# Two masked attentions of a fused decoder: value products on four column quarters, scores of the second on 64-row strips

## The edit

In both attentions the value products swap operands: the values, placed by head into 32-column blocks (zeros elsewhere), are the stationary operand on one quarter of the array's columns, and the turned unit of 128 columns moves. Blocks of ones (`member`) take the sums of the exponentials in the same way into the other half of the bank. The result comes out turned, so the transposes of the quotient go. The copy of the products is ScalarE's, the reciprocal of the spread sums (256 columns) VectorE's, the product and the split into high and low parts GpSimd's. Scores are issued two units at a time into four banks. In the second attention the queries are kept in two masked sets instead of four, and a unit's scores use 64 rows of the array; two neighbouring units use different halves.

First attention (cut):

```diff
-        va = sb("va", [P, 2, H0, DK0 + 1])
+        va, member = sb("va", [P, 2, H0, 2 * DK0]), sb("member", [P, 2, 2 * DK0])
-        ring_s = Ring(banks[0:2], ...)
-        ring_o = Ring(banks[2:4], pv_done, sem("o_freed"), range(4))
+        ring_s = Ring(banks[0:4], ...)
+        ring_o = Ring(banks[6:8], pv_done, sem("o_freed"), range(4))
+        PRODUCTS, LAG, DEEP, GIVEN = NU // 2, 2, 4, 4
...
+        def divide_and_split(pool, it, q):
+            pool.wait_ge(ring_o.freed, nth(it, 4, q, 2))
+            pool.wait_ge(o_lo, nth(it, 4, q - 1, 2))
...
+            den = sums[:, q % 2, 2 * P:]
+            nc.gpsimd.tensor_tensor(attn, sums[:, q % 2, 0:2 * P], den, ALU.mult).then_inc(divided, 1)
...
+            nc.gpsimd.tensor_copy(oh[:, part, toks], src).then_inc(divided, 1)
...
+            nc.gpsimd.tensor_tensor(ol[:, part, toks], src, oh[:, part, toks].bitcast(F32), ALU.subtract).then_inc(o_lo, 1)
...
+                    def copy_sums(q):
+                        act.wait_ge(pv_done, nth(it, PRODUCTS, PRODUCTS // 4 * (q + 1) - 1, GIVEN))
+                        act.wait_ge(o_lo, nth(it, 4, q - 2, 2))
+                        nc.scalar.activation(sums[:, q % 2, 0:2 * P], ring_o.tiles[q % 2][:, 0:2 * P], ACT.Copy).then_inc(copied, 1)
...
-                    def divide(q):
-                        dve.wait_ge(pv_done, nth(it, NU, 4 * q + 3, 2))
-                        o = ring_o.tiles[q % 2][:, 0:16 * (DK0 + 1)].rearrange("p (h d) -> p h d", d=DK0 + 1)
-                        link(nc.vector.reciprocal(rden[:, :], o[:, :, DK0]))
-                        nc.vector.tensor_tensor(attn[...], o[:, :, 0:DK0], rden[...], ALU.mult)
+                    def invert(q):
+                        dve.wait_ge(copied, nth(it, 4, q))
+                        nc.vector.reciprocal(sums[:, q % 2, 2 * P:], ring_o.tiles[q % 2][:, 2 * P:]).then_inc(ring_o.freed, 1)
...
+                    def values(p):
+                        j, e = divmod(p, KT)
...
+                        for m in range(2):
+                            for kind in range(2):
+                                for strip in range(4):
+                                    r, h = strip // 2, 2 * (strip % 2) + m
+                                    place = kind * 2 * P + (e % 2) * P
+                                    ins = nc.tensor.matmul(
+                                        bank[32 * strip:32 * strip + 32, place:place + P],
+                                        member[:, m] if kind else va[:, j, 8 * e + 4 * r + h],
+                                        probsT[:, (2 * p + r) % DEEP, h * P:(h + 1) * P],
+                                        start=p % 2 == 0 and m == 0 and kind == 0, stop=True, skip_group_check=True)
+                        ins.then_inc(pv_done, 1)
+                    for k in range(NU // 2 + LAG):
+                        i = 2 * k
+                        if i < NU:
+                            ring_s.to_fill(pe, it, i + 1)
+                            scores(i)
+                            scores(i + 1)
+                        if 2 <= i <= NU:
+                            turn(i - 2)
+                        if k >= LAG:
+                            values(k - LAG)
+                        if 2 <= i <= NU:
+                            turn(i - 1)
...
-                            for h in range(4):
-                                c0 = (4 * (u % 4) + h) * (DK0 + 1)
-                                ins = nc.tensor.matmul(bank_o[:, c0:c0 + DK0 + 1],
-                                                       probsT[:, n % 2, h * P:(h + 1) * P], va[:, j, 4 * u + h],
-                                                       start=True, stop=True)
...
-                    for j in range(2):
-                        ring_o.wait_taken(pe, it, 2 * j + 1)
-                        transposes(attn[:, j], ring_v, it, ("attn", j))
```

Second attention, what differs:

```diff
-        qz, kT = sb("qz", [P, CH1, KT, 2 * P]), sb("kT", [P, KT, 2 * P])
+        qz, kT = sb("qz", [P, 2, KT, 2 * P]), sb("kT", [P, KT, 2 * P])
+        TURN = (0, 2, 1, 3)
+        PRODUCTS, LAG, DEEP, GIVEN = NU // 2, 3, 8, 4
...
-                            nc.tensor.matmul(bank[:, :].rearrange("p (h k) -> p h k", h=M1),
-                                             qz[:, r, e, j * P:(j + 1) * P], km[:, :, e, j * P:(j + 1) * P],
+                        e, r = u // CH1, TURN.index(u % CH1)
+                        rows, toks = slice(64 * (r // 2), 64 * (r // 2) + 64), slice(j * P, (j + 1) * P)
+                        nc.tensor.matmul(ring_s.value(it, i)[1][:, :].rearrange("p (h k) -> p h k", h=M1),
+                                         qz[rows, r % 2, e, toks], km[rows, :, e, toks], start=True, stop=True)\
+                            .then_inc(ring_s.filled, 1)
...
+                        for m in (2 * half, 2 * half + 1):
+                            for kind in range(2):
+                                for r in range(CH1):
+                                    place = kind * 2 * P + (e % 2) * P
+                                    ins = nc.tensor.matmul(
+                                        bank[EH * r:EH * r + EH, place:place + P],
+                                        member[:, m] if kind else va[:, j, e * CH1 + r, m],
+                                        probsT[:, (4 * quad + TURN[r]) % DEEP, m * P:(m + 1) * P],
+                                        start=p % 4 == 0 and m == 0 and kind == 0, stop=True, skip_group_check=True)
```

More of the change, by code:

```diff
@@ L307, in attention0 @@
         x_in, res_in = sem("x_in"), sem("res_in")
-        x_hi, attn_hi, km_ready = sem("x_hi"), sem("attn_hi"), sem("km")
+        x_hi, km_ready = sem("x_hi"), sem("km")
         probs_ready, pv_done, chain = sem("probs"), sem("pv"), sem("chain")
         pair = lambda *names: [(n, j) for n in names for j in range(2)]
-        ring_s = Ring(banks[0:2], sem("s_filled"), sem("s_freed"), list(range(NU)) + pair("x"), pair("x"))
-        ring_o = Ring(banks[2:4], pv_done, sem("o_freed"), range(4))
+        SPARE, SKIPPED = 2, 2
@@ L314, in attention0 @@
+        ring_s = Ring(banks[0:4], sem("s_filled"), sem("s_freed"), list(range(NU)) + pair("x", "out"),
+                      list(range(SPARE)) + pair("x"))
+        ring_o = Ring(banks[6:8], pv_done, sem("o_freed"), range(4))
+        divided, copied, o_lo = sem("divided"), sem("copied"), sem("o_lo")
+        STEPS = 2
+        PRODUCTS, LAG, DEEP, GIVEN = NU // 2, 2, 4, 4
         ring_a = Ring(banks[4:6], sem("a_filled"), sem("a_freed"), list(range(NU)) + pair("k", "q", "v"),
                       pair("k", "q", "v"))
-        ring_v = Ring(banks[6:8], sem("v_filled"), sem("v_freed"), pair("attn", "out"))
@@ L317, in attention0, with run @@
-        LINKS = NU + 4
-        def run(eng, enter, project, attend):
+        LINKS = NU
+        def run(eng, enter, project, attend, last_enter=lambda: None, last_project=lambda: None):
             with eng.Fori(0, PAIRS - 1) as it:
                 attend(it, lambda: enter(it, it + 1), lambda: project(it, it + 1))
-            attend(PAIRS - 1, lambda: None, lambda: None)
+            attend(PAIRS - 1, last_enter, last_project)
+        out_at = len(ring_s.uses) - 2
+        def divide_and_split(pool, it, q):
+            j, part = q // 2, slice(2 * (q % 2), 2 * (q % 2) + 2)
+            toks = slice(j * P, (j + 1) * P)
+            pool.wait_ge(ring_o.freed, nth(it, 4, q, 2))
+            pool.wait_ge(o_lo, nth(it, 4, q - 1, 2))
+            carry(pool)
+            den = sums[:, q % 2, 2 * P:]
+            carry(pool)
+            nc.gpsimd.tensor_tensor(attn, sums[:, q % 2, 0:2 * P], den, ALU.mult).then_inc(divided, 1)
+            pool.wait_ge(divided, nth(it, 4 * STEPS, STEPS * q + STEPS - 2))
+            pool.wait_ge(ring_s.filled, nth(it, len(ring_s.uses), out_at + j, len(ring_s.first) - len(ring_s.uses)))
+            carry(pool)
+            src = attn.rearrange("p (e n) -> p e n", e=2)
+            nc.gpsimd.tensor_copy(oh[:, part, toks], src).then_inc(divided, 1)
+            pool.wait_ge(divided, nth(it, 4 * STEPS, STEPS * q + STEPS - 1))
+            carry(pool)
+            nc.gpsimd.tensor_tensor(ol[:, part, toks], src, oh[:, part, toks].bitcast(F32), ALU.subtract).then_inc(o_lo, 1)
@@ L347, in _ @@
             def _(pool):
+                nc.gpsimd.memset(va[:, :, :, :], 0.0).then_inc(set_up, 1)
                 nc.gpsimd.memset(qz[:, :, :, :], 0.0).then_inc(set_up, 1)
-                nc.gpsimd.memset(va[:, :, :, DK0:], 1.0).then_inc(set_up, 1)
+                nc.gpsimd.memset(member[:, :, :], 0.0).then_inc(set_up, 1)
+                pool.wait_ge(set_up, 3)
+                nc.gpsimd.memset(bass.AP(member, 0, [[4 * DK0, P], [3 * DK0, 2], [1, DK0]]), 1.0).then_inc(set_up, 1)
+                for it in range(PAIRS):
+                    for q in range(4):
+                        divide_and_split(pool, it, q)
             @block.scalar
@@ L391, in attend @@
                                 .then_inc(probs_ready, 1)
```

(153 more changed lines are left out.)

97 lines of the change are left out of this document (30 added, 67 removed).

## The computation

```python
q, k, v = (proj(w_q), proj(w_k), proj(w_v))
scores = jnp.einsum('bhqd,bhkd->bhqk', q, k) / jnp.sqrt(jnp.float32(D_K))
attn = jax.nn.softmax(scores, axis=-1)
out = jnp.einsum('bhqk,bhkd->bhqd', attn, v)
out = out.transpose(0, 2, 1, 3).reshape(B, S, HIDDEN)
return jnp.einsum('bse,oe->bso', out, w_o)
```

## The kernel as it stood

| quantity | value |
|---|---|
| median of 3 runs | 2347.25 us (2346.87 to 2349.13) |
| profiled execution, its own time | 2350.0 us |
| its span | 2348.3 us |
| mean granted TensorE clock | 0.972 |
| PE / DVE / ACT / POOL busy | 94 / 68 / 51 / 37% of the span |
| 57 to 330 us: PE / DVE / ACT busy, clock | 244.4 / 153.9 / 110.8 us, 0.94 |
| 1990 to 2280 us (second attention): PE / DVE / ACT busy, clock | 278.4 / 174.0 / 144.5 us, 0.99 |
| second attention, one peak reduction / one subtraction (DVE) | 687 / 691 ns |
| second attention, one exponential / one copy of the turned unit (ACT) | 630 / 595 ns |

### Profiler output for the unedited kernel

How to read it: one execution, slowest core, us unless ns; L and a number is a source line. 1 busy time by engine, 2 the same in 40 slices (tenths; PEclk the granted TensorE clock), 3 DMA queues, 4 the chain that set the end, 5 groups by cost and what they waited for, 6 DMA issues and landing times. The chain is left out here.

```text
span 2348.3 us, 40167 instructions
## 1 busy us (share of the span) xinstructions
PE 2218.0 (94%) x12992; PEld 1786.1 (76%) x12992; DVE 1599.1 (68%) x2358; ACT 1188.1 (51%) x1703; POOL 880.2 (37%) x583
## 2 busy tenths in 40 slices
PE   7999877999999999999999999999997799999987
PEld 6777666778878878878878877878876678777766
DVE  5445666886686686687687687687685665656567
ACT  4444423574574574574474475475473255545541
POOL 0000012484484484485385385385284100000001
PEclk9999888999999999999999999999998899999988
DMA  3000011111011011011011011011010200010000
GB/s 126 9 18 0 20 39 64 51 55 37 28 55 37 28 55 37 28 55 37 28 55 37 27 53 39 19 53 39 15 52 1 94 1 10 0 40 0 1 1 37
DMA packets 39422, 80.96 MB, mean 34 GB/s; under 512 B 8713, under 2 KB 10377, under 8 KB 39369
## 3 DMA queue, kind: packets, MB, share of 16 engines
q1 hardware_dynamic: 39288, 80.01, 10.1%
q0 software_dynamic: 80, 0.26, 0.0%
HBM read 77.37 MB, written 2.88 MB: 34 GB/s over the span
## 5 line engine op out<-in xcount | busy, mean ns | idle before, releaser
L1308 DVE SCALAR_TENSOR_TENSOR m_conv<-m_x,m_par,m_conv 128x508 f32<-128x508 f32 (+2 forms) x384 | 283.7, 739 | 26.0 <-ACT m_conv L1176 3.9
L1394 DVE TENSOR_TENSOR m_decay<-m_decay,m_cb 128x1024 f32<-128x1024 f32 x128 | 226.3, 1768 | 69.7 <-ACT m_decay L1252 69.7
L1149 POOL TENSOR_TENSOR m_yg<-m_yg,m_gate 128x512 f32 (+1 forms) x128 | 220.5, 1723 | 127.8 <-DVE m_yg L1413 86.0
L222 PE MATMUL m_x<-m_x_high,m_wih 128*128 128x512 f32 x512 | 221.0, 432 | 4.4 <-DVE m_conv L1308 4.4
L1422 DVE TENSOR_TENSOR m_ygl<-m_yg,m_ygh 128x512 fp32r<-128x512 f32 x128 | 88.9, 695 | 180.7 <-ACT m_ygh L1169 179.9
L1252 ACT ACTIVATE m_decay<-m_decay 128x1024 f32<-128x1024 f32 x128 | 135.9, 1062 | 144.6 <-DVE m_decay L1403 139.1
L1122 POOL TENSOR_TENSOR m_wil<-m_raw_in,m_wih 128x1024 fp32r<-128x1024 f32 x64 | 206.6, 3228 | 0.0
L222 PE MATMUL m_y<-m_woh,m_ygh 128*128 128x512 f32 x512 | 202.7, 396 | 2.0 <-DVE m_ygl L1422 1.4
L1169 ACT ACTIVATE m_ygh<-m_yg 128x512 fp32r<-128x512 f32 x128 | 80.5, 629 | 241.8 <-PE m_y L222 233.1
L222 PE MATMUL m_x<-m_x_high,m_wil 128*128 128x512 f32 x512 | 201.6, 394 | 0.0
L222 PE MATMUL m_x<-m_x_low,m_wih 128*128 128x512 f32 x512 | 200.2, 391 | 0.0
(11 more groups left out here) (369 smaller groups left out, 5396.2 us busy)
## 6 DMA issues: line engine op xcount, KB each, us to landing
m_raw_in<-in_w_chunks SPq DMA_DIRECT2D x64, 512.0 KB, 3.3
m_raw_out<-in_w_out SPq DMA_DIRECT2D x64, 256.0 KB, 3.5
a_raw<-in_w_attn SPq DMA_DIRECT2D x4, 1024.0 KB, 9.5
m_raw_bc<-in_w_bc SPq DMA_DIRECT2D x8, 512.0 KB, 4.5
a_xin<-in_x SPq DMA_DIRECT2D x4, 512.0 KB, 3.5
res<-in_x SPq DMA_DIRECT2D x1, 2048.0 KB, 17.5
l_cin<-in_ctx SPq DMA_DIRECT2D x8, 256.0 KB, 2.6
m_diff_s<-cs_parts SPq DMA_DIRECT2D x128, 6.0 KB
```

The source lines that it names most:

```text
L222: ins = nc.tensor.matmul(out, a, b, start=first and k == 0 and m == 0, stop=last and k == n - 1 and m == 2)
L1149: nc.gpsimd.tensor_tensor(y, y, gate[:, i, half], ALU.mult).then_inc(gated, 1)
L1308: ins = nc.vector.scalar_tensor_tensor(out=acc[:, :, d:], in0=bank[:, :, :P - d], scalar=taps(TAPS - 1 - d), in1=acc[:, :, d:], op0=ALU.mu ...
L1394: nc.vector.tensor_tensor(decay[:, half], decay[:, half], cb[:, 4 * half:4 * half + 4, :].rearrange("p b l -> p (b l)").unsqueeze(1) .to_b ...
```

## Timing with the edit

The edit saved 3.9% of the run time.

| | median | runs |
|---|---|---|
| before | 2347.06 us | 4, 2346.32 to 2349.13 |
| after | 2256.39 us | 4, 2255.66 to 2257.94 |

The ratio is 0.9613, with a 95% interval of 0.9597 to 0.9630: 90.7 us less. The mean granted clock is the same in both profiled executions (0.972 and 0.973), so the clock does not explain the difference.

The account below looks back on a forecast made before the run. The prediction took TensorE to bound the first attention (1.86 us a unit) and VectorE the second (1.60). Savings of 12 + 63 + 15 - 8 = 82 us gave 2265 us, range 2232 to 2308.

Parts of the forecast that it names:

- TensorE bounds both attentions and saves by parallel quarters: Middle of both attentions: TensorE never waits, 2.19 us a unit; value products on four quarters take 0.53 us instead of 0.82.
- The estimate of 0.033 us a pass on quarters: New value products, both attentions: 32 passes for two units, four at once, 0.033 us each, estimated from column halves.
- The reciprocal of 256 columns takes 1.75 us: VectorE, per quarter: about 1.75 us at 6 ns a column; 0.44 a unit in the first attention, 0.22 in the second.
- In the second attention TensorE needs 1.43 us a unit and VectorE, at 1.60, sets the pace: Second attention: TensorE 0.47 + 0.43 + 0.53 = 1.43 us, VectorE 1.38 + 0.22 = 1.60; with bubbles 1.70.
- The units save 12 + 63 = 75 us: Units of both attentions: 64 in the first save 12 us, 128 in the second save 63 us.
- The allowances for idle gaps: Bubbles added to a unit: first attention from TensorE's 1.86 to 2.0 us, second from VectorE's 1.60 to 1.70.
- The work between the pairs gets 15 us shorter and the two ends 8 us longer: Quotient's transposes and split waits go, 15 us; at each attention's last pair copy, reciprocal, GpSimd passes lie bare, 8 in all.
- The strongest way to the other side: Value products: quarters don't overlap, 0.107 us a pass, 1.7 us a unit; time near 2440 us; chance of slower 0.06.

## Afterwards

### Why the prediction was right, and where its steps missed

The main cause is that the four column quarters of TensorE's array work at the same time. Before the change TensorE set the pace in the middle of both attentions, at 2.19 us for a unit of four heads; after it a unit takes 1.875 us in the first and 1.62 in the second (a turn of TensorE's order, two units, takes 3.75 and 3.25). With the same products in another order, one quarter after the other, the kernel took 2374.6 us instead of 2256.4, more than the 2347.1 before the change. The change in operand order, the narrow weight loads and the work moved to other engines are in that kernel too, so with most of the overlap gone they lose. The second cause is the pair of score products side by side on 64 rows each: with full rows the kernel took 2273.3 us, so beside the packed value products it is worth 16.9 of the 90.7 us.

Point by point:

- *TensorE bounds both attentions and saves by parallel quarters.* Right. The sign and the size of this came from older products in the same trace: on column halves they cost 0.062 us each. The prediction set this against the 0.277 us that one lasts, which says little: full-width passes of the same length start 0.107 us apart in the same trace. That 0.107 is what the 0.062 has to be set against, and it bears the step out. The estimate of 0.033 us a pass on quarters met 1.01/32 = 0.032. The Trainium skill, page "TensorEngine Tiling (Array Packing)", section "Key Properties", says that different tiles can load and multiply in parallel. The trace agrees: 0.027 us a pass with alternating quarters against 0.11 within one.
- *The reciprocal of 256 columns takes 1.75 us*, carried on from 16 and 32 columns at 6 ns a column. It took 1.751 and 1.750.
- *In the second attention TensorE needs 1.43 us a unit and VectorE, at 1.60, sets the pace.* The step missed, and it was luck that the time came near (1.70 forecast with idle gaps, 1.62 measured). With the reciprocal replaced by a copy, the turn of two units stayed at 3.25 us: TensorE sets it. Its sum lacked the price of changing the height of the products: 0.35 us a turn, seen in 4.10 us against 3.75 when both units use one strip and when all rows are used. 1.43 + 0.18 = 1.61 is the measured 1.62. The weight load that follows the 64-row scores starts only with its product, where between equal shapes it runs 0.43 us ahead. The Trainium skill, page "TensorEngine Tiling (Array Packing)", section "Key Properties", says that a change of tiling mode drains TensorE. The late load and the 0.35 us for one turn agree with it. VectorE comes so close behind (two reductions and subtractions, 2.76 us, and a share of 0.44 for the reciprocal) that some of the reciprocals stall TensorE, for 0.3 to 1.2 us; all reciprocals together cost 2256.4 - 2244.5 = 11.9 us more than copies would.
- *The units save 12 + 63 = 75 us.* Undersized: in the steady turns it was 64 x 0.315 = 20 and 128 x 0.57 = 73. The allowances for idle gaps, 0.14 and 0.10 us a unit over the slower engine, were too large: in the steady turns TensorE never waits.
- *The work between the pairs gets 15 us shorter and the two ends 8 us longer.* This is the term that failed. In the profiled executions the two attentions gave 94.0 us, of which the steady turns are 93, so some 1 us is left of the forecast 7. Read directly, from a pair's last scores to the next pair's first, it is 32.5 us instead of 31.4 in the first attention and 32.2 instead of 33.8 in the second, where 2 us less was forecast for each. The two ends, from the last scores to the first work of the next stage, are as long as before within 0.2 us, where the forecast had 8 us of uncovered work in all.

  The transposes did go: from the first projection to the output product it is 17.1 us instead of 19.2 in the first attention. But the emptying of the deeper pipeline in front of it takes 10.0 us instead of 6.6, in part because more value products now stand behind the last scores. There two reciprocals stand on VectorE around the split of the next input, and TensorE waits 1.29 us for that split (with copies the turn from one pair to the next is 31.4 us instead of 32.5).

  In the second attention the stalls behind reciprocals (1.2 + 0.3 us in each of the first three pairs) take back a part. So does the clock, by about 2 us: at the start of the first two pairs, behind a turn in which TensorE was busy for 3.5 and 3.3 of 5.2 us, the granted clock was 0.54 and 0.57 for one turn, mostly the lower of its two levels, 1.2 GHz. That turn took 3.72 and 3.46 us, where the third pair's took 2.72 at a clock of 1.00. Also, 2.19 us was not paid by every unit before: 31 steps took 65.4 us and not 67.9, as a pair's first units have no value products yet.

The sum, 82 us forecast against 90.7, is near partly by luck: the two errors, 75 for 93 and 7 for about 1, went opposite ways. The strongest way to the other side (0.107 us a pass without overlap) did not come about, but its price was real: within one quarter a pass costs 0.11 us.

### What to carry to other kernels

If products with few stationary columns bound a stage, put them on different column groups and alternate the groups from one product to the next: the order alone was worth 118 us here. Price packing from start to start of groups in the trace, and look there for older packed products. When packing leaves one engine just below another, count what comes in lumps: a long operation on the second engine can stall the first even where the averages say that it fits.

### What the runs showed of the hardware

- Changing between products on 64 rows and on 128 costs TensorE 0.35 us for a there and back with transposes on both sides, in three pieces (0.20 + 0.05 + 0.10). With full rows it is gone. The weight load behind 64-row scores starts with its product (2013.87 and 2013.88 us), while between two 128-row products it starts 0.43 us ahead (104.59 and 105.02). Whether a turn with one change fewer would save a part was not tried.
- A change between full width and column quarters has a price too, a smaller one: in the first attention the four transposes ahead of the value products take 0.53 us instead of the 0.43 before the change, and the last eight passes of the value products 0.33 instead of 0.22.
- Two passes in the same column quarter start 0.11 us apart; eight passes over four quarters take 0.22 us, 0.027 each, a quarter of that price.
- VectorE's reciprocal from PSUM took 0.25 us for 16 columns, 0.35 for 32 and 1.75 for 256, so 6 ns for each further column; a copy of 256 columns took 0.42 us.
